# A new order of operations in the attention, and constant products between the weight pieces, in an audio encoder layer on eight cores

## What was changed

No arithmetic is added to the result. Four products of constants are put between weight pieces (two ahead of piece 1, one each ahead of pieces 2 and 3). GpSimd's share of the channel bias is added to the bank ahead of the last piece instead of after it. The lists of all engines are reordered in the embedding and the attention: on TensorE `transposes(0)` goes ahead of `embed(2)`, `scores(0)` behind `transposes(2)`, and the last unit's projections ahead of the scores of batch 1; on ScalarE `take_xnT(2)` goes ahead of the first `exps`; the sum of the last unit's queries goes from VectorE to GpSimd. Later in the attention, where the loop over the batches was, calls stand one by one in an order of their own. In the expert stage ScalarE takes some side tiles sooner, and the bias of a side tile is called on its own; the order of TensorE's products stays. Several helpers state waits of their own that they had from the order before. The core of the diff:

```diff
+BETWEEN = (0, 2, 1, 1, 0, 0, 0, 0)
...
             first_root(2)
-
-            pool.wait_ge(rstd_done, 4)
-            pool.tensor_scalar(xn[:, 2, :], h[:, 2, :], mean_var[:, 0, 2, 0:1], rstd[:, 0, 2:3],
-                               ALU.subtract, ALU.mult).then_inc(xn_done, 1)
+            first_norm(2)
             first_root(3)
             add_keys(1)
             add_queries(1)
             pair(1)
-
-            pool.wait_ge(obias_done, 1)
-            pool.wait_ge(marker_xn, 1)
-            pool.tensor_tensor(h[0:NB, MT, :], h[0:NB, MT, :], obias[0:NB, :], ALU.add).then_inc(m_biased, 1)
+            add_marker_obias()
             add_keys(2)
             pair(2)
+            add_queries(2)
...
             take_v(0)
-            nc.scalar.activation(qm_pad[:, 0:HEADS], const("headmask"), ACT.Copy, scale=qm[:, :]).then_inc(query_set, 1)
+            set_queries()
+            take_v(1)
+            take_xnT(2)
             exps(0, 0)
             exps(0, 1)
-            take_v(1)
-            take_xnT(2)
             exps(0, 2)
             exps(0, 3)
             exps(1, 0)
+            exps(1, 1)
+            exps(1, 2)
             take_v(2)
-            exps(1, 1)
-            take_pT(0)
-            exps(1, 2)
             marker_exp()
             exps(1, 3)
-            for b in range(2, NB):
-                exps(b, 0)
-                exps(b, 1)
-                take_recT(b - 2)
-                take_pT(b - 1)
-                exps(b, 2)
-                exps(b, 3)
-            nc.scalar.activation(warm_act[:, :], one, ACT.Gelu)
-            take_recT(NB - 2)
+            take_pT(0)
...
             embed(1)
             first_stats(1)
+            first_norm(0)
             first_mean(1)
             first_eps(1)
-            first_norm(0)
             embed(2)
             first_norm(1)
             first_stats(2)
-            dve.wait_ge(rope_in, 16)
+            first_mean(2)
+            first_eps(2)
+            take("qp", 0)
+            embed(3)
             take("k", 0)
             take("kp", 0)
-            first_mean(2)
+            first_stats(3)
+            take("q", 0)
+            first_mean(3)
             add_keys(0)
-            take("q", 0)
-            first_eps(2)
-            take("qp", 0)
+            first_eps(3)
+            take("k", 1)
+            take("kp", 1)
+            take("qp", 1)
+            first_norm(3)
             add_queries(0)
-            embed(3)
-            first_stats(3)
-            take("k", 1)
-            first_mean(3)
-            take("kp", 1)
-            first_eps(3)
+            take("q", 1)
+            add_out_bias()
             lows(0, 0)
-            take("q", 1)
             lows(0, 1)
-            first_norm(3)
-            take("qp", 1)
             lows(0, 2)
+            take("kp", 2)
+            take("k", 2)
             lows(0, 3)
-            dve.wait_ge(setup_ready, 2)
-            v.tensor_tensor(obias[:, :], bank(OBIAS_BANK)[:, 0:HID], const("ob"), ALU.add).then_inc(obias_done, 1)
-            take("k", 2)
-            take("kp", 2)
+            take("qp", 2)
             lows(1, 0)
             lows(1, 1)
...
-            def keep_warm(n, times):
-
+            def keep_warm(n, times, free=None):
+
+                if free is not None:
+                    pe.wait_ge(free, 1)
...
+                keep_warm(7, BETWEEN[d])
                 pe.wait_ge(conv_in[d], 16)
                 for j in range(KCH):
                     if j == POOL_J and d < POOL_CB:
                         continue
                     c = const("cb")[:, j * PER_CHAN + d:j * PER_CHAN + d + 1]
-                    mm(bank(4)[:, 0:HID], c.to_broadcast([P, P]), conv_sb[:, d, j, :], start=(j == 0 and d == 0), stop=False)
-            pe.wait_ge(cb_sum_done, POOL_CB - 1)
-            mm(bank(4)[:, 0:HID], one.to_broadcast([P, P]), cb_sum[:, :], start=False, stop=True).then_inc(bias_sum, 1)
+                    ins = mm(bank(4)[:, 0:HID], c.to_broadcast([P, P]), conv_sb[:, d, j, :], start=(j == 0 and d == 0),
+                             stop=(j == KCH - 1 and d == PER_CHAN - 1))
+                if d == PER_CHAN - 2:
+                    pe.wait_ge(cb_sum_done, POOL_CB - 1)
+                    mm(bank(4)[:, 0:HID], one.to_broadcast([P, P]), cb_sum[:, :], start=False, stop=False)
+            ins.then_inc(bias_sum, 1)
...
+            transposes(0)
...
+            embed(2)
+            keep_warm(4, FILL, h_done)
+            project("qp", 0)
+            embed(3)
+            project("k", 0)
+            project("kp", 0)
             transposes(1)
-            embed(3)
+            project("q", 0)
             project_v(0)
             project("k", 1)
             project("kp", 1)
             project("q", 1)
-            scores(0)
             project("qp", 1)
             project_v(1)
+            project_bias()
             transposes(2)
-            pe.wait_ge(taken["qp"], 2)
-            pe.wait_ge(wo_in, 16)
-            pe.wait_ge(bv_done, 1)
-            mm(bank(OBIAS_BANK)[:, 0:HID], bv_wide[:, :], wo_sb[:, :], start=True, stop=True).then_inc(setup_ready, 1)
-
+            scores(0)
+            project("kp", 2)
             project("k", 2)
-            project("kp", 2)
+            project("q", 2)
+            project("qp", 2)
             scores(1, (0, 1))
-            project("q", 2)
-            transpose_probs(0, 0)
-            transpose_probs(0, 1)
-            project("qp", 2)
-            project_v(2)
-            transpose_probs(0, 2)
-            transpose_probs(0, 3)
             marker_scores()
             scores(1, (2, 3))
-            for b in range(1, NB):
-                transpose_probs(b, 0)
-                transpose_probs(b, 1)
-                if b >= 2:
-                    project_out(b - 2)
-                if b + 1 < NB:
-                    scores(b + 1, (0, 1))
-                else:
-                    marker_transpose()
-                transpose_sums(b - 1)
-                weigh(b - 1)
-                transpose_probs(b, 2)
-                transpose_probs(b, 3)
-                if b + 1 < NB:
-                    scores(b + 1, (2, 3))
-                if b == NB - 1:
-                    marker_values()
+            transpose_probs(0, 0)
+            project_v(2)
+            transpose_probs(0, 1)
+            transpose_probs(1, 0)
```

More of the change, by code:

```diff
@@ L426, in add_obias, with first_norm, add_marker_obias, copy_v @@
                                    ALU.add).then_inc(h_biased, 1)
+            def first_norm(b):
+                pool.wait_ge(rstd_done, b + 2)
+                pool.wait_ge(xn_done, b)
+                pool.tensor_scalar(xn[:, b, :], h[:, b, :], mean_var[:, 0, b, 0:1], rstd[:, 0, b:b + 1],
+                                   ALU.subtract, ALU.mult).then_inc(xn_done, 1)
+            def add_marker_obias():
+                pool.wait_ge(obias_done, 1)
+                pool.wait_ge(marker_xn, 1)
+                pool.tensor_tensor(h[0:NB, MT, :], h[0:NB, MT, :], obias[0:NB, :], ALU.add).then_inc(m_biased, 1)
+            def copy_v(u):
+                pool.wait_ge(taken["v"], u + 1)
+                for b in range(*UNITS[u]):
+                    pool.tensor_copy(v_sb[:, b, :].rearrange("p (i d) -> p i d", d=HD), v_rows(b)).then_inc(v_copied, 1)
             def first_root(b):
@@ L442, in _, with add_side @@
             pair(1)
-            pool.wait_ge(obias_done, 1)
-            pool.wait_ge(marker_xn, 1)
-            pool.tensor_tensor(h[0:NB, MT, :], h[0:NB, MT, :], obias[0:NB, :], ALU.add).then_inc(m_biased, 1)
+            add_marker_obias()
             add_keys(2)
             pair(2)
+            add_queries(2)
+            spread_sums(0)
             weigh_marker(0)
-            spread_sums(0)
             add_obias(0)
             add_obias(1)
[L453 to L457, removed]
+            copy_v(0)
+            copy_v(1)
+            copy_v(2)
+            def add_side(k):
+                pool.wait_ge(side_taken, k + 1)
+                if k > 0:
+                    pool.wait_ge(side_added, k)
+                t = side_tile(k // SIDE_STEPS)
+                pool.tensor_tensor(h[:, t, :], h[:, t, :], side_y[:, k % 2, :], ALU.add).then_inc(side_added, 1)
             def second_root(n):
@@ L471, in _ @@
             spread_sums(NB - 1)
[L472 to L483, removed]
+            second_root(2)
+            second_root(3)
+            add_side(0)
+            add_side(1)
+            second_root(4)
+            add_side(2)
+            add_side(3)
+            add_side(4)
+            add_side(5)
+            add_side(6)
+            add_side(7)
+            add_side(8)
+            add_side(9)
+            add_side(10)
+            add_side(11)
+            add_side(12)
+            add_side(13)
+            add_side(14)
+            add_side(15)
+            add_side(16)
+            add_side(17)
         @block.scalar
@@ L638, in _ @@
-            take_x2T(0)
```

(272 more changed lines are left out.)

109 lines of the change are left out of this document (50 added, 59 removed).

## The computation

```python
# x: (32, 1024, 48); 1024 steps -> 128 tokens of 8 steps; hidden 128
emb  = series[..., None] * chan_w + chan_b             # 8 numbers per channel
z    = einsum('btpc,ocp->bto', patches(emb), conv_w) + sinusoidal_pe
h    = concat([marker, z], axis=1)                     # 129 rows per batch
# attention: 8 heads of 16, rope on the queries and keys, softmax over 129 keys
h = h + attn(layernorm(h), qkv_w, qkv_b, out_w, out_b)
# experts: 8 of 128 -> gelu -> 128, all computed; the two best logits are mixed
h = h + ffn(layernorm(h), Wg, bg, W1, b1, W2, b2)
```

## Baseline

| | before |
|---|---|
| time, median of 3 | 67.7 us (67.38 to 67.74) |
| profiled execution | 67.65 us, span 65.9 us on core 0 |
| spans of the 8 cores | 64.1 to 65.9 us |
| TensorE matmul busy | 57.7 us (88%), 428 instructions |
| VectorE busy | 44.8 us (68%) |
| ScalarE busy | 38.1 us (58%) |
| GpSimd busy | 31.3 us (48%) |

### Its profile

How to read it: one execution, slowest core, us unless ns; L and a number is a source line. 1 busy time by engine, 2 the same in 40 slices (tenths; PEclk the granted TensorE clock), 3 DMA queues, 4 the chain that set the end, 5 groups by cost and what they waited for, 6 DMA issues and landing times.

```text
span 65.9 us, 1532 instructions; the slowest of 8 cores (64.1 to 65.9 us)
## 1 busy us (share of the span) xinstructions
PE 57.7 (88%) x428; PEld 46.2 (70%) x429; DVE 44.8 (68%) x183; ACT 38.1 (58%) x142; POOL 31.3 (48%) x76
## 2 busy tenths in 40 slices
PE   5993799997999579998999979999999999999900
PEld 2332699996797347764657549869999999999800
DVE  0320899538699949879179987889963989655620
ACT  2631774004543894589998895243867685755710
POOL 6370598603317675997110515132563465225640
PEclk9999965899999999999999999999999999999999
DMA  0887999999720000000000000000000000200002
GB/s 0 119 146 220 254 298 276 336 271 287 296 82 10 0 5 0 5 0 0 0 10 0 0 0 0 0 0 0 0 10 0 5 0 13 66 0 0 0 1 80
DMA packets 3591, 4.59 MB, mean 70 GB/s; under 512 B 504, under 2 KB 3328, under 8 KB 3584
## 3 DMA queue, kind: packets, MB, share of 16 engines
q1 hardware_dynamic: 3576, 4.51, 25.1%
q10 hardware_dynamic: 8, 0.00, 0.0%
HBM read 4.24 MB, written 0.26 MB: 68 GB/s over the span
## 4 chain that ended last, share of the span: by engine, by line
PE 66%; DMA 9%; DVE 7%; ACT 5%; issue 4%; SPq 3%; POOL 1%; POOLq 1%; DVEq 0%; ACTq 0%
PE banks L1307 11%; PE banks L1296 11%; DMA conv_sb<-convw 9%; PE banks L1106 8%; PE banks L1183 5%; PE banks L1159 4%; PE banks L1224 4%; ACT probs L525 3%; PE banks L1194 3%; PE banks L1117 3%; PE banks L1226 3%; PE banks L1231 2%; SPq L310 2%; PE banks L1365 2%; PE banks L1283 2%
## 5 line engine op out<-in xcount | busy, mean ns | idle before, releaser
L525 ACT ACTIVATE probs<-banks,low 128x129 f32<-128x129 f32 x32 | 11.4, 377 | 3.1 <-DVE low L767 3.0
L483 POOL TENSOR_TENSOR h<-h,side_y 128x128 f32<-128x128 f32 x18 | 8.2, 455 | 8.5 <-ACT side_y L573 7.8
L344 POOL TENSOR_TENSOR rstd<-var_eps,power 128x1 f32<-128x1 f32 (+1 forms) x10 | 5.5, 554 | 14.1 <-DVE var_eps L853 7.2
L1307 PEld LDWEIGHTS banks<-w_sb,hid 128*128 128x128 f32 x80 | 11.6, 191 | 0.8
L1307 PE MATMUL banks<-w_sb,hid 128*128 128x128 f32 x80 | 12.1, 275 | 0.0
L564 ACT ACTIVATE hid<-banks,main_sb 128x256 f32<-128x256 f32 (+1 forms) x16 | 7.6, 476 | 5.6 <-PE banks L1296 5.3
L1296 PE MATMUL banks<-x2T,w_sb 128*128 128x256 f32 (+1 forms) x32 | 9.8, 387 | 0.0
L948 DVE SCALAR_TENSOR_TENSOR h<-banks,gate,h 128x128 f32<-128x128 f32 (+1 forms) x24 | 7.5, 337 | 2.6 <-PE banks L1307 2.4
L1106 PEld LDWEIGHTS banks<-conv_sb,early_sb 128*128 128x128 f32 x42 | 7.0, 255 | 2.9 <-DMA conv_sb<-convw 1.9
L1106 PE MATMUL banks<-conv_sb,early_sb 128*128 128x128 f32 x42 | 7.5, 350 | 1.6 <-DMA conv_sb<-convw 1.6
L767 DVE TENSOR_REDUCE low<-banks 128x2 f32<-128x258 f32 x16 | 6.4, 422 | 2.4 <-PE banks L1183 2.1
(11 more groups left out here) (142 smaller groups left out, 110.1 us busy)
## 6 DMA issues: line engine op xcount, KB each, us to landing
conv_sb<-convw SPq DMA_DIRECT2D x8, 192.0 KB, 5.6
w_sb<-w SPq DMA_DIRECT2D x2, 512.0 KB, 8.4
x_sb<-xt SPq DMA_DIRECT2D x4, 192.0 KB, 6.5
out<-h SPq DMA_DIRECT2D x2, 128.0 KB
wqkv_sb<-wqkv SPq DMA_DIRECT2D x1, 192.0 KB, 6.1
rope_sb<-rope SPq DMA_DIRECT2D x1, 192.0 KB, 6.0
b_sb<-b2bd SPq DMA_DIRECT2D x1, 192.0 KB, 8.6
main_sb<-main SPq DMA_DIRECT2D x1, 87.5 KB, 6.5
```

The costliest lines, as they stand in the source:

```text
L344: return pool.tensor_tensor(rstd[0:rows, norm, tiles], var_eps[0:rows, norm, tiles], power[0:rows, 0:tiles.stop - tiles.start], ALU.pow).t ...
L483: pool.tensor_tensor(h[:, t, :], h[:, t, :], side_y[:, k % 2, :], ALU.add).then_inc(side_added, 1)
L525: ins = nc.scalar.activation(probs[:, s, i, :], bank(r)[:, e * KEYS:(e + 1) * KEYS], ACT.Exp, bias=low[:, s, i:i + 1], scale=-1.0, accum_o ...
L1307: return mm(dst, hid[:, n % HID_BUFS, i * P:(i + 1) * P], w2_sb[:, e, :], start=True, stop=True)
```

## Measured

Faster: a run takes 2.9% less time than it did.

The changed kernel took 65.69 us (median of 4, 65.3 to 66.29) beside 67.54 us (67.32 to 67.74) for the kernel before: a ratio of 0.971, 95% interval 0.9641 to 0.9779, so 1.85 us faster. The ratios in this document compare fast executions alone, which is why they can differ a little from the quotient of two medians. The profiled execution took 65.52 us, with a span of 63.7 us on core 2; the other cores took 62.5 to 63.4 us.

A forecast was written before the change was run, and what follows sets the result against it. The prediction took the kernel to be bound by different things in turn: TensorE on the weight pieces, neither engine full from 20 to 24 us, TensorE from 28 to 42.5 us. 67.7 - 0.8 - 0.5 = 66.4 us, range 65.2 to 67.6.

The forecast's parts named there:

- The term for the attention: Embedding and attention: first exponentials behind the last queries' and keys' transposes, projections sooner, using part of TensorE's idle time; 0.5 us.
- the term for the weight stage: Ahead of the attention: constant products should keep TensorE's clock up; 0.8 us for the slowest core (65.1 us against 65.9).
- The expert stage: After the attention: forecast to stay as it is, with no term in the sum.
- The step that failed in the attention: Attention: the new order can use part of TensorE's 1.16 and 0.93 us of idle time, counted as 0.5 us.
- The delay that was feared: Attention: ScalarE's exponentials wait for later transposes and TensorE starves; 1.5 us late against 0.8 won gives 68.4 us.
- The move of the queries' sum to GpSimd: Attention: GpSimd takes the sum of the last queries off VectorE, which has less idle time there; no size given.
- the mechanism: Weight pieces: constant products fill part of a 1.32 us TensorE gap and keep the clock up, which was 0.60 on core 0.
- GpSimd's weight sums as what the embedding waits for: Before the embedding on core 0: it can't start before these sums end at 12.83 us; it started at 13.57, 0.74 us later.

## Afterwards

### Why the prediction was right about the time and wrong about where it comes from

**The time.** The prediction of 66.4 us, range 65.2 to 67.6, held the measured 65.69 us, and the kernel was faster by 1.85 us where 1.3 was forecast. But the forecast took 0.8 us from the weight stage and 0.5 us from the attention, and the slowest cores of the two profiles show 0.29 and 1.99. The term for the attention was too small by 1.5 us. In this pair of profiles the term for the weight stage was too large by 0.5, and partly made up for it; that the sum came within 0.7 us is in part luck.

**The main cause is the new order in the attention.** From the first embedding product to the first hidden product a core took 29.09 us before and 27.10 us now. With the weight stage changed alone this stage stayed at 29.1 us on most cores (up to 29.77) and the kernel at 0.989 of the time before; with the changed kernel's four constant products taken out it stayed at 27.1 to 27.3 us, and the kernel at 0.981. TensorE bounds the stage and its idle time fell: the slowest core before was busy for 26.60 of the 29.09 us, the slowest now for 25.94 of 27.10, so 1.3 us of idle time and 0.7 us of busy time are gone. Of the busy time, 0.32 us is the marker's projection, which now stands behind the first hidden product and so is moved and not saved. The rest was not taken apart; some is probably products that used to stand alone, as a projection that followed a wait took 0.49 us in the chain, and one that follows another product 0.22. The expert stage, which took the marker's projection over, is 0.08 us longer.

**The step that failed in the attention** was counting 0.5 us out of the 1.16 and 0.93 us of idle TensorE, as if the new order could use about a quarter of it. It used nearly all: 0.15 and 0.17 us are left in the same windows. The largest single piece that was isolated is the place of four scores. Before, half of batch 2's scores came after the weighing of batch 0, VectorE's minimum of them stood ahead of its division of batch 0, and TensorE's projection waited for the division:

```profile
32.36 0.31 ACT L539 COPY recT<-banks 128x128 f32<-128x128 f32 x1
...
32.72 0.43 DVE L767 TENSOR_REDUCE low<-banks 128x2 f32<-128x258 f32 x1 [1.35 <-PE banks L1183]
...
33.06 0.28 DVE L792 TENSOR_TENSOR attT<-banks,recT 128x128 f32<-128x128 f32 x1
...
33.40 0.30 PEld L1231 LDWEIGHTS banks<-wo_sb,attT 128*128 128x128 f32 x2 [0.36 <-DVE attT L792]
```

VectorE was idle for 1.35 us with the division behind that minimum. But in this kernel the minimum is not the whole cause: ScalarE's copy of the transposed row sums, which the division needs too, ended only at 32.67 us, so the minimum held the division back by 0.4 us at most; the new order has that copy ahead of batch 2's exponentials. With only the four late scores put back behind the weighing in the changed kernel, the stage took 28.17 us instead of 27.2. That is the price of this one call in the new order, as large as half of the gain, and not a share of the gain, since the parts of the order do not add up. There TensorE lost 0.38 us before the weighing, in time that the four scores had filled, and the rest around the projection, where the division had its inputs at 31.0 us and started at 32.47, behind a minimum that had waited 1.16 us for those scores. The Trainium skill says in "TensorE: Matmul & The Clock Gate", section "Architectural detail: the array is 16× 32×32, not 1× 128×128", that the queues of ScalarE and VectorE are strictly first in, first out. The trace agrees: with its inputs ready for 1.4 us, the division still started behind the minimum.

**The early and the late part need each other,** which the forecast did not see, since it named only moves of the early part. With the late part put back to the old order the stage took 29.4 us, with the early part put back 28.6 to 28.8 us (on the two cores whose clock stayed up), against 29.1 with both old and 27.2 with both new. Scores that come early need banks that batch 1's exponentials have left; with the old early part TensorE stood 1.2 us for them. With the new early part the transposed rows of the last two batches are copied before the first exponential, and their projections to queries and keys stand ahead of batch 1's scores. ScalarE then runs its exponentials, and after the first it has no wait over 0.18 us before one, on any core. That this is what makes the banks free in time is read from the traces; no run changed it alone.

**The delay that was feared came, and TensorE did not starve behind it.** The forecast held against the change that the first exponentials stand behind the transposes of the last queries and keys. They do: they start 8.0 us after the first embedding product before and 10.2 us now. But before, ScalarE then stopped again and again for minima and for values, and its last exponential ended at 25.2 us after that mark; now it ends at 24.4. TensorE's waits for exponentials come to 0.2 us on core 2 between 17 and 40 us. Three of the gaps in ScalarE's old train, and then the first exponential on core 2 of the changed kernel, the only one of its 32 with a gap before it:

```profile
21.58 0.37 ACT L525 ACTIVATE probs<-banks,low 128x129 f32<-128x129 f32 x1 [1.31 <-DVE low L767]
25.89 0.37 ACT L525 ACTIVATE probs<-banks,low 128x129 f32<-128x129 f32 x1 [0.96 <-DVE low L767]
29.26 0.37 ACT L525 ACTIVATE probs<-banks,low 128x129 f32<-128x129 f32 x1 [0.26 <-DVE low L767]
```

```profile
23.48 0.37 ACT L562 ACTIVATE probs<-banks,low 128x129 f32<-128x129 f32 x1 [0.72 <-DVE low L835]
```

**The move of the queries' sum to GpSimd** was noted without a price. It has one: with the sum back on VectorE the stage took 27.9 us instead of 27.2.

**The weight stage: the mechanism held, and the size is not settled.** The forecast was that the constant products keep TensorE's clock up, and that this is worth 0.8 us to the slowest core. The granted clock fell to half on five of eight cores before, and on none in the changed kernel's profile; with the four products taken out again it fell on two of eight, and the latest first embedding product came 0.9 us later than in like kernels that have them. The Trainium skill says in "TensorE: Matmul & The Clock Gate", section "What's actually happening", that half rate is the default state and activity releases it; the fall behind idle time and the effect of products that compute nothing agree. The products do one thing more, which the forecast did not have: they end the half speed that some cores start with. In the changed kernel the 24 bias products ahead of the last piece's took 0.12 to 0.14 us each on all eight cores; with the constants taken out the last 28 or 32 ahead of that piece took 0.13 to 0.21 us each, and 0.16 or more on six of the eight.

What they did not do is help the slowest core much. Core 2 of the changed kernel was at half speed up to 9.6 us, by its durations. From its first weight piece at 5.23 us to the embedding at 13.28 TensorE had no idle time, and 1.7 us of that went to the constant products themselves (6.21 to 7.06, 7.92 to 8.34 and 9.20 to 9.62 us). The forecast took GpSimd's weight sums as what the embedding waits for; on this core they ended at 12.26 us, and the embedding stood behind TensorE's own products. Why this core started at half speed and others did not is not shown: core 7 of the kernel with the weight stage alone got its first piece later still, at 5.49 us, and ran it at full speed.

How much the stage is worth to the time of the slowest core depends on the draw. This pair of profiles gives 0.29 us (13.57 to 13.28), the median cores 0.86 us (12.92 to 12.06), and the kernel with the weight stage changed alone took 0.989 of the time before, which is 0.7 us, with an interval from nothing to 1.5. So the 0.8 us are not refuted, but they were not well founded: they were the difference between the spans of a core at 0.974 and one at 1.00. The second of these began its embedding 1.62 us sooner and lost 0.95 us again in the next stage, where TensorE also waited 0.39 us for an input tile.

**The expert stage** was forecast to stay, and did: 23.24 us before, 23.32 now. TensorE's order in it is not quite the old one, though: four of the sixteen hidden products stand sooner, with no gain to be seen.

### What to carry to other kernels

On engines that take their lists in order, look for an instruction that waits for another engine and has ready work behind it on which a third engine waits; try moving the call that feeds the waiting one before making any engine faster. Here putting one such call back cost 1.0 us. An order is a whole: half of this one gave between +0.3 and -0.5 us, all of it -1.9. And when an order delays the start of a long train, ask when the train ends, and how often it stops on the way. For a metric that takes the slowest core, size a gain on the core that is worst off after the change, not on the one that is slowest before it, and don't take the difference of two cores for the worth of the one thing in which they are seen to differ.

### What the runs showed of the hardware that was not expected

**Half speed at a granted clock of 1.00.** The constant pair took 1.06 us on core 2 of the changed kernel and 0.60 us on core 0, and the window of core 2 in which it ran is shown with a clock of 1.00.

```profile
6.21 1.06 PE L1164 MATMUL banks<-const-bfloat16-1.0 128*128 128x512 bf16 x2
```

```profile
5.10 0.60 PE L1164 MATMUL banks<-const-bfloat16-1.0 128*128 128x512 bf16 x2
```

```profile
6.00:8.30 2.30, 2.30 (x9) 1.76 (x9) 1.80 (x6) 1.49 (x5) 1.18 (x3) 1.00 0.97 255
```

The eight constant products at the start took 3.57 us on core 2, 0.45 each, and 3.25 us on core 0. So until the embedding starts the durations show TensorE's clock and the column can miss it: in the kernel without the constant products, core 0 took 0.19 us for each of 28 products from 7.98 us on, at a column of 1.00.

**An addition on VectorE beside one on GpSimd.** The sum of the last queries, 128x256 with both operands in SBUF, took 0.45 us on VectorE on every core of the kernel before and 0.73 to 0.77 us on the eight cores of the kernel in which GpSimd's own two-operand addition (L429) ran at the same time. The Trainium skill says in "GPSIMD Engine Reference", section "1. Specifications", that GpSimd shares its SBUF interfaces with VectorE, with contention where a VectorE instruction has two SBUF inputs; these two durations agree, though no run here changed only the overlap.

**A clock that falls in the attention.** With the old early and the new late order the granted clock of core 3 was 1.00 up to 30 us, with 0.74 us of idle TensorE in the window before it, and then 0.52 and 0.50:

```profile
26.00:30.00 4.00, 3.26 (x30) 1.98 (x28) 3.25 (x10) 3.19 (x16) 3.99 (x11) 1.00 0.01 2
30.00:34.00 4.00, 3.58 (x26) 2.54 (x27) 1.65 (x7) 2.65 (x15) 0.52 (x2) 0.52 0.00 0
34.00:38.00 4.00, 4.00 (x29) 2.70 (x28) 2.35 (x9) 2.10 (x9) 0.18 (x1) 0.50 0.00 0
```

No other profile here shows that in the attention, but one execution without a profile may have had it: of the kernel with four scores put back, it took 72.09 us, with a mean clock of 0.84 on two cores. TensorE's 1.2 us stand before batch 2's scores is on cores 0 and 6 too, whose clock stayed up, so it is not enough by itself. What sets the fall off stays open.
